# Attention over 32 images: new instruction queues for the first eight tiles, and another order of the three passes of a split product

**Profiler page.** The page is one execution under the profiler, slowest core; times in us unless marked ns, Lnnn a source line. Parts: engine busy times, 40 slices in busy tenths (PEclk is TensorE's granted clock), DMA queues, the critical chain, the costliest instruction groups (busy, mean ns, idle before and its releaser), DMA issues.

```text
span 1690.4 us, 23398 instructions
## 1 busy us (share of the span) xinstructions
PE 1679.6 (99%) x8578; PEld 839.2 (50%) x8578; DVE 1284.0 (76%) x2797; ACT 864.5 (51%) x1251; POOL 258.2 (15%) x164
## 2 busy tenths in 40 slices
PE   9899999999999999999999999999999999999999
PEld 5455454544454545454544545454545454545454
DVE  8877777777777777777778777777777777777764
ACT  7455544555544555455555455554555554555442
POOL 0211110111101111011111011110111110111100
PEclk9999999999999999999999999999999999999999
DMA  4555555555556555565556555565654655555454
GB/s 128 109 112 131 107 125 137 109 129 106 131 125 130 115 128 109 128 131 111 129 106 137 125 132 113 105 132 127 134 106 107 133 128 133 114 120 116 101 109 116
DMA packets 559362, 203.94 MB, mean 121 GB/s; under 512 B 541969, under 2 KB 542225, under 8 KB 559250
## 3 DMA queue, kind: packets, MB, share of 16 engines
q1 hardware_dynamic: 559104, 202.45, 55.2%
q10 hardware_dynamic: 146, 0.01, 0.0%
HBM read 34.61 MB, written 33.55 MB: 40 GB/s over the span
## 4 chain that ended last, share of the span: by engine, by line
PE 97%; DVE 2%; ACT 0%; issue 0%; POOL 0%; DVEq 0%
PE ps_s L820 39%; PE ps_x L820 19%; PE ps_o L889 13%; PE ps_o L890 13%; PE ps_o L891 13%; DVE negmax L552 0%; ACT prob L402 0%; DVE p_lo L581 0%; DVE norm L655 0%; DVE t_lo L535 0%; PE ps_x L904 0%; DVE shift L565 0%; POOL rstd L326 0%; DVE norm L529 0%; PE ps_x L803 0%
## 5 line engine op out<-in xcount | busy, mean ns | idle before, releaser
L410 ACT ACTIVATE p_hi<-prob,inverse 128x1024 f16<-128x1024 f32 x256 | 294.0, 1148 | 390.0 <-DVE inverse L576 390.0
L402 ACT ACTIVATE prob<-ps_s,shift,unscale 128x1024 f32<-128x1024 f32 x256 | 308.1, 1203 | 257.2 <-DVE shift L565 257.2
L552 DVE TENSOR_REDUCE negmax<-ps_s 128x1 f32<-128x1024 f32 x256 | 312.2, 1220 | 112.7 <-PE ps_s L820 112.6
L820 PE MATMUL ps_s<-n_hi,t_hi 128*128 128x512 f16 x1024 | 388.4, 379 | 1.6 <-DVE t_lo L535 1.3
L820 PE MATMUL ps_s<-n_hi,t_lo 128*128 128x512 f16 x1024 | 388.1, 379 | 0.0
L820 PE MATMUL ps_s<-n_lo,t_hi 128*128 128x512 f16 x1024 | 388.1, 379 | 0.0
L889 PE MATMUL ps_o<-pt_hi,v_hi 128*128 128x512 f16 (+1 forms) x1024 | 387.2, 378 | 0.4 <-DMA pt_lo<-p_lo 0.4
L890 PE MATMUL ps_o<-pt_lo,v_hi 128*128 128x512 f16 (+1 forms) x1024 | 387.2, 378 | 0.0
L891 PE MATMUL ps_o<-pt_hi,v_lo 128*128 128x512 f16 (+1 forms) x1024 | 387.2, 378 | 0.0
L581 DVE SCALAR_TENSOR_TENSOR p_lo<-prob,inverse,p_hi 128x1024 f16<-128x1024 f32 x256 | 329.5, 1287 | 1.4 <-ACT p_hi L410 1.4
L331 POOL TENSOR_TENSOR n_lo<-norm,n_hi 128x1024 f16<-128x1024 f32 x62 | 132.0, 2130 | 315.2 <-ACT n_hi L364 315.2
(11 more groups left out here) (131 smaller groups left out, 1709.3 us busy)
## 6 DMA issues: line engine op xcount, KB each, us to landing
ximg<-in_x SPq DMA_DIRECT2D x31, 1024.0 KB, 5.3
out<-ximg SPq DMA_DIRECT2D x31, 1024.0 KB, 4.7
pt_hi<-p_hi SPq DMA_TRANSPOSE x256, 3.0
pt_lo<-p_lo SPq DMA_TRANSPOSE x256, 3.1
ximg<-in_x SPq DMA_DIRECT2D x2, 512.0 KB, 5.4
out<-ximg SPq DMA_DIRECT2D x3, 256.0 KB, 2.0
wqk<-in_qkv_w SPq DMA_DIRECT2D x1, 512.0 KB, 4.2
wv<-in_qkv_w SPq DMA_DIRECT2D x1, 256.0 KB, 6.0
```

The source lines that it names most:

```text
L402: nc.scalar.activation(prob[:, j, :], ps_s[g % 2][:, :], ACT.Exp, bias=shift[:, j:j + 1], scale=unscale[:, 0:1], accum_out=rowsum[:, j:j + ...
L410: nc.scalar.activation(p_hi[:, j, :], prob[:, j, :], ACT.Copy, scale=inverse[:, j:j + 1]).then_inc(phi_ready, 1)
L552: V.tensor_reduce(negmax[:, g % GT:g % GT + 1], ps_s[g % 2][:, :], AX.X, ALU.max, negate=True).then_inc(max_ready, 1)
L820: last = T.matmul(dst, lhs(k), rhs(k), start=(n == 1), stop=(n == 3 * chunks))
```

**Old kernel.**

| what | before |
| --- | --- |
| time, median of three runs (lowest to highest) | 1693.84 us (1692.78 to 1694.36) |
| the profiled execution, its own time | 1692.33 us |
| its span | 1690.4 us |
| PE busy | 1679.6 us, 99% |
| PE weight loads busy | 839.2 us, 50% |
| DVE busy | 1284.0 us, 76% |
| ACT busy | 864.5 us, 51% |
| POOL busy | 258.2 us, 15% |
| PE busy in 30:40, 40:50, 50:60, 60:70 us | 8.66, 9.59, 6.25, 9.48 of 10 |
| PE busy in each stretch looked at between 70 and 1680 us | all of it |
| granted clock over the span | 1.0 |

**Reference program.**

```python
def group_norm(x, w, b):                      # 8 groups of 32 channels
    xr = x.reshape(B, 8, C // 8, H, W)
    mean, var = xr.mean(axis=(2, 3, 4), keepdims=True), xr.var(axis=(2, 3, 4), keepdims=True)
    h = ((xr - mean) * rsqrt(var + 1e-5)).reshape(B, C, H, W)
    return h * w[None, :, None, None] + b[None, :, None, None]

B, C, H, W = 32, 256, 32, 32                  # float32, N = H * W = 1024 tokens
h = group_norm(x, norm_w, norm_b)
qkv = einsum('bchw,oc->bohw', h, qkv_w) + qkv_b[None, :, None, None]
q, k, v = split(qkv, 3, axis=1)
q = q.reshape(B, C, N).transpose(0, 2, 1); k = k.reshape(B, C, N); v = v.reshape(B, C, N).transpose(0, 2, 1)
attn = softmax(einsum('bqc,bck->bqk', q, k) * C ** -0.5, axis=-1)
h = einsum('bqk,bkc->bqc', attn, v).transpose(0, 2, 1).reshape(B, C, H, W)
out = x + einsum('bchw,oc->bohw', h, proj_w) + proj_b[None, :, None, None]
```

**Modification.** In `split_product` the passes of a chunk come as high-high, low-high, high-low instead of high-high, high-low, low-high; the first of each pair is the stationary operand. In the queues of ACT, DVE and TensorE the work up to the eighth tile (number 7) is written out in another order, and the loops begin at tile 8. GpSimd takes the inverse deviation of image 1 before it adds the bias to image 0, and that no longer waits for the low probabilities of tile 3. The load of image 2 is issued right behind that of image 1, not at tile 1.

```diff
--- before.py
+++ after.py
@@ -295,14 +295,14 @@
             sp.dma_start(wv[:, :, :].rearrange("p t c -> p (t c)"), qkv_v[:, 2, :]).then_inc(wv_loaded, 16)
             sp.dma_start(wpt[:, :, :].rearrange("p t c -> p (t c)"),
                          proj_w_t.rearrange("(p t) c -> p (t c)", t=CK)).then_inc(projw_loaded, 16)
-            for b in range(1, XRING - 2):
+            for b in range(1, XRING - 1):
                 load(b)
 
             for g in range(END):
                 b, i = divmod(g, QT)
                 if 1 <= g <= SLOTS:
                     transpose(g - 1)
-                if i == LOAD_AT and b + XRING - 2 < B:
+                if i == LOAD_AT and b > 0 and b + XRING - 2 < B:
                     load(b + XRING - 2)
                 if g in STORES:
                     b = STORES[g]
@@ -335,7 +335,6 @@
                 if b == 0:
                     pool.wait_ge(bout_ready, 1)
                     pool.wait_ge(nlo0[2], 1)
-                    pool.wait_ge(plo_ready, GT)
                 else:
                     pool.wait_ge(n32_ready, b * CK)
                 for c in range(CK):
@@ -348,10 +347,11 @@
                             channel_multiplier=1).then_inc(ident_ready, 1)
             pool.wait_ge(consts, 1)
             inverse_deviation(0)
-
+            inverse_deviation(1)
             add_bias(0)
             for b in range(1, B):
-                inverse_deviation(b)
+                if b > 1:
+                    inverse_deviation(b)
                 for h in range(2):
                     split_low(b, h)
                 add_bias(b)
@@ -453,25 +453,32 @@
             probability_high(0)
             exponent(2)
             v_high(0, 1)
+            t_high(0, 0, 1)
             probability_high(1)
+            t_high(0, 1, 1)
             exponent(3)
-            for m in range(CK):
-                t_high(0, m, 1)
             for k in range(2, GT):
                 probability_high(k)
                 v_high(0, k)
             v_high(0, GT)
             exponent(GT)
             v_high(0, GT + 1)
-            probability_high(GT)
             exponent(GT + 1)
             v_high(0, FILL)
-            for h in range(2):
-                split_high(1, h)
-
-            for g in range(FILL, SLOTS + 1):
+            probability_high(GT)
+            split_high(1, 0)
+            v_high(0, FILL + 1)
+            split_high(1, 1)
+            probability_high(GT + 1)
+            exponent(FILL)
+            for m in range(CK):
+                t_high(1, m, 0)
+            exponent(FILL + 1)
+            probability_high(FILL)
+
+            for g in range(QT, SLOTS + 1):
                 b, i = divmod(g, QT)
-                if FILL < g < SLOTS:
+                if g < SLOTS:
                     v_high(b, i)
                 probability_high(g - 1)
                 if g < SLOTS:
@@ -734,39 +741,58 @@
             logit_shift(2)
             v_low(0, 0)
             probability_low(0)
-            invert(1)
-            scale_inverse(1)
+            for g in range(1, 3):
+                invert(g)
+                scale_inverse(g)
+            v_low(0, 1)
+            t_low(0, 0, 1)
             maximum(3)
             top_logit(3)
             logit_shift(3)
-            invert(2)
-            scale_inverse(2)
-            v_low(0, 1)
+            t_low(0, 1, 1)
             probability_low(1)
-            for m in range(CK):
-                t_low(0, m, 1)
             invert(3)
             scale_inverse(3)
-            for k in range(2, GT):
-                probability_low(k)
-                v_low(0, k)
+            probability_low(2)
+            v_low(0, 2)
+            maximum(GT)
             query_term(0, GT)
-            maximum(GT)
             top_logit(GT)
             logit_shift(GT)
+            v_low(0, 3)
             v_low(0, GT)
+            probability_low(3)
+            group_stats(1)
+            maximum(GT + 1)
             query_term(0, GT + 1)
-            maximum(GT + 1)
             top_logit(GT + 1)
             logit_shift(GT + 1)
+            normalise(1)
             invert(GT)
             scale_inverse(GT)
-            v_low(0, GT + 1)
-            group_stats(1)
+            for k in range(GT + 1, FILL):
+                v_low(0, k)
+            query_term(0, FILL)
+            v_low(0, FILL)
             probability_low(GT)
-            normalise(1)
-
-            for g in range(FILL, END):
+            invert(GT + 1)
+            scale_inverse(GT + 1)
+            maximum(FILL)
+            top_logit(FILL)
+            logit_shift(FILL)
+            query_term(0, FILL + 1)
+            v_low(0, FILL + 1)
+            probability_low(GT + 1)
+            maximum(FILL + 1)
+            top_logit(FILL + 1)
+            logit_shift(FILL + 1)
+            for m in range(CK):
+                t_low(1, m, 0)
+            invert(FILL)
+            scale_inverse(FILL)
+            probability_low(FILL)
+
+            for g in range(QT, END):
                 b, i = divmod(g, QT)
                 if g < SLOTS:
                     query_term(b, i)
@@ -815,7 +841,7 @@
             def split_product(dst, ah, al, bh, bl, chunks):
                 n = 0
                 for k in range(chunks):
-                    for lhs, rhs in ((ah, bh), (ah, bl), (al, bh)):
+                    for lhs, rhs in ((ah, bh), (al, bh), (ah, bl)):
                         n += 1
                         last = T.matmul(dst, lhs(k), rhs(k), start=(n == 1), stop=(n == 3 * chunks))
                 return last
@@ -973,9 +999,9 @@
             scores(2)
             for k in range(2):
                 v_piece(0, k)
+            t_piece(0, 0, 1)
             scores(3)
-            for m in range(CK):
-                t_piece(0, m, 1)
+            t_piece(0, 1, 1)
             for k in range(2, GT):
                 v_piece(0, k)
             for g in range(GT, FILL):
```

**Effect.** The kernel needs nearly the same time, 0.3% less.

The kernel after takes 1688.11 us (median of 8 runs, 1687.64 to 1688.82), the kernel before 1693.75 us (8 runs, 1692.28 to 1694.44). The ratio is 0.997, with a 95% interval of 0.996 to 0.998: faster by 5.6 us. The profiled execution after took 1687.99 us with a span of 1686.0 us; that of before took 1692.33 us with a span of 1690.4 us. So the two profiled executions stand only 4.3 us apart, and 1.3 us of the medians' difference is not in them.

What follows compares the result with a forecast made beforehand. TensorE was taken to bound the kernel, saturated after the fill. Its 5.9 us of fill waits, less 1.1 remaining and 0.8 new, gave 4.0 us gained, with 0 us for the passes: 1689.8 us, between 1687.2 and 1693.2 us.

Steps and rivals of the forecast that it cites:

- a gain of 4.0 us from these waits: Fill, first 70 us: TensorE's five waits of 5.9 us, less 1.1 left over and 0.8 of new waits.
- TensorE bounds the kernel: Whole kernel: never idle once the pipeline has filled, so only matmul pitch and idle time in the first 70 us count.
- The wait before the scores of tile 4: Fill: key pieces whose low halves stand behind a low probability on VectorE are taken earlier; 1.3 us falls to about 0.3.
- The wait for the low tokens of image 1: Fill: statistics now precede the maximum of tile 5, about 2.5 us sooner; 1.6 us falls to 0.3.
- The wait for the low value piece of tile 7: Fill: TensorE's wait of 2.1 us for this piece should shrink to 0.3 us.
- The last two waits: Fill: the last two of TensorE's five waits should fall to 0.2 us together.
- New waits of 0.8 us: Fill: new waits, such as the value piece of tile 4 behind a low probability, may cost 0.8 us.
- The strongest way to slower: GpSimd's bias and VectorE's normalisation of image 1 slow each other; waits grow 2 us, to 1695.8 us; chance of slower 0.06.
- The order of the passes is worth 0 us: Split products: repeated weights save nothing, as loads L890 and L891 of the values product both take 215 ns; 0 us.

**Why the prediction was right in sign and range, and where its steps missed.**

The kernel became faster by 5.6 us (1693.75 to 1688.11 us), and the main cause is the new order of the queues up to the eighth tile. With the new queues alone, without the new passes and the moved load, it took 1688.85 us, 0.7 us from the whole change. The moved load gained nothing: from the 161st matmul to the 401st TensorE took 52.38 us before, 48.30 with the new queues alone and 48.29 after. What TensorE gained in the fill is its waits between 30 and 70 us: 4.06 us less idle time, out of 6.0. Forecast were 1689.8 us and a gain of 4.0 us from these waits.

- TensorE bounds the kernel, so that only its waits in the fill and its pitch count: right, but not complete. From 70 to 1680 us it is never idle in either kernel; its clock in the fill and at the start counts too (last point).
- The wait before the scores of tile 4 falls from 1.3 to 0.3 us: right, 1.34 to 0.33 us. But it was worth little by itself. With the key pieces moved alone those scores came 1.0 us sooner and the end of the last wait only 0.23 us, since TensorE waited longer for the transposed probabilities.
- The wait for the low tokens of image 1 falls from 1.6 to 0.3 us, because the statistics come 2.5 us sooner: 1.60 to 0.47 us; they came 3.8 us sooner, of which 1.7 us were left at the low tokens. The part of the queues from tile 4 on decides, in which this wait and the next lie. With it alone, the key pieces left in their old place, the kernel took 1689.26 us, and 3.44 of the 4.08 us from the 161st matmul to the 401st were gained.
- The wait for the low value piece of tile 7 falls from 2.1 to 0.3 us: it went altogether. VectorE had taken that piece at 59.38 us, behind a low probability of 3.23 us where the mean is 1.29; now it takes it ahead of that, at 54.64 us. This is read from the two timelines; no run moved this piece or the statistics by themselves.
- The last two waits, for the transposed probabilities and for the low halves of image 1's key pieces, 0.9 us together, fall to 0.2 us: wrong. They stayed at 0.41 and 0.50 us.
- New waits of 0.8 us: one came, before the value piece of tile 4, of 0.25 us. The misses of these last three points nearly cancel: -0.3, +0.7 and -0.55 us of waits against the forecast.
- The strongest way to slower, that GpSimd's bias and VectorE's normalisation meet: they did meet, and the two normalising instructions took 2.25 instead of 1.53 us. But the bias ended 3.0 us before GpSimd was wanted, and the low tokens came 1.7 us sooner all the same.
- The order of the passes is worth 0 us: the step that failed, by 0.41 us. It was argued from matmuls of 512 columns, where repeated and new weights are both 215 ns apart; there the trace bore it out. The value pieces have 257 columns, their loads leave only 12 ns between them, and there six matmuls went from 663.3 to 661.7 ns. All of it stands in the second of their two chunks, though weights were repeated in both, so why the order matters there stays open. Over the 247 pieces behind the 401st matmul this is 0.41 us; the traces count 1605.30 against 1604.89 us from there to the last, alike in five kernels with the old passes and in two with the new. The Trainium skill ("TensorE: Matmul & The Clock Gate", section "Back-to-back issue gap") gives the isolated gap of a warm matmul by its columns N alone, as N / 2.4 + 2.5 ns; as an estimate by that formula this is 109.6 and 215.8 ns. By it the passes change nothing; the trace has 110.3 to 110.6 and 215.9 ns, close, but not the same for both orders.
- The granted clock was left out. The runs of the kernel before fall into two groups 1.7 us apart (16 with a mean of 1692.44, 14 with 1694.17 us); their mean granted clock is 1.0 in all of the first and 0.998 or 0.999 in all of the second. Profiles of two kernels with the same long waits, one with the new passes alone and one with the moved load alone, show 1.2 instead of 2.4 GHz granted behind these waits, in the first from 61.8 to 65.2 us, behind the second of them, in the other from 58.1 to 65.2 us, behind the first. This makes the stretch from the 161st matmul to the 401st 0.95 and 1.25 us longer than before. The profile that the prediction was read from has a clock of 1.0 there, and so hides this. With TensorE kept busy in its two longest waits by stand-in matmuls, and nothing else changed, none of 11 runs lay above 1693.47 us, where 9 of 20 runs of before did, and the mean was 0.45 us lower. After the change no group is left: 8 runs within 1.2 us, all with a clock of 1.0. The clock counts once more at the start, where the change does nothing: TensorE comes to the short intervals between 7.4 and 10.6 us after the kernel's start, and the 161st matmul starts at 29.61 to 30.93 us in the eight profiles.

The sum fits. The two profiled executions are 4.34 us apart: 4.09 us in the fill and 0.41 in the passes, less 0.15 us of a later start. Between the means, before 1693.46 and after 1688.14 us, are 5.3 us, of which the waits are 4.1, the passes 0.41 and the clock behind the waits 0.45 by the stand-ins. The 0.4 us left are less than the start alone varies, and no run tells what they are. So the forecast gain of 4.0 us was the size of the waits alone, and right there partly because its misses cancelled; the other 1.6 us of the medians are the passes, the clock, and which runs the median of before fell upon. The time came 1.7 us under the forecast for a reason of this kind: the 4.0 us were taken off a median of 1693.84 us, which lies in the group with the lower clock, but read from a profile at full clock, which took 1692.33 us. Taken off the latter they give 1688.3 us.

**What to carry to other kernels.**

Where one engine is saturated behind the fill, its idle time in the fill is most of the prize, and the waits are linked, not a list to be added up: trace the last long ones back (here to statistics and tokens, and to a short piece behind a long one in VectorE's queue) and move that work first, as an earlier wait that is removed alone is for the most part paid again further on (here 1.0 us at the first wait gave 0.23 us at the end). When the runs of a kernel fall into two groups, compare the granted clock of the runs and of several profiles before trusting one profile or one median, and compare stretches between the same two matmuls, which a late start does not blur. A price read at one matmul width holds for that width only, so read it at every width that the change touches.

**What the runs showed of the hardware.**

TensorE's granted clock can fall within a kernel that is 99% busy, right behind waits, and filling the waits with other matmuls keeps it up (11 of 11 runs at 1.0, where 9 of 20 had 0.998 or 0.999 and a time over 1693.6 us). In the kernel with the new passes alone it stood at 1.2 GHz from 61.8 to 65.2 us, after waits of 1.30 and 2.14 us within the 6 us before it; with the moved load alone it stood there from 58.1 to 65.2 us, after a wait of 2.2 us, with a second one of 1.6 us in between. The profile of before had idle stretches of 1.60 and 2.15 us and kept 2.4 GHz, so such waits make a fall possible and do not settle it. The three kernels with the new order from tile 4 on have no wait over 1.35 us in the fill, and all their 26 runs have a mean clock of 1.0.

The clock is low at the start too. Matmuls of 512 columns start 0.43 us apart there, and the first rise to 0.22 us comes at 7.4 us in the profile of before, at about 10.1 with the new queues alone and at 10.5 and 10.6 us in the two profiles with a fall; what links a late rise and a fall stays open. The granted clock in the rows by stretch reads 1.00 from 0 to 10 us all the same, so at the start the clock has to be read from the intervals. The low clock of the first microseconds agrees with what the Trainium skill says ("TensorE: Matmul & The Clock Gate", section "What's actually happening"), that the lower clock is the default and activity releases it.

VectorE's low probability of tile 5 took 3.23 us before and 2.71 us after, against a mean of 1.29 us, both times partly beside GpSimd's low tokens of image 1 (53.97 to 58.18 and 52.23 to 56.60 us). The Trainium skill ("SBUF — State Buffer", section "SBUF: two separate sides") tells of a port pair that a VectorE instruction with two SBUF inputs and a GpSimd instruction that reads SBUF hold in turns, the whole instruction long. The durations agree with it, but no run took the overlap away. The 1.9 us over the mean stood ahead of the low value piece that TensorE waited 2.15 us for.
